# Product tiles made two at a time by one VectorE instruction in the last five layer passes

## What was changed

The four product buffers become one tensor, so that two neighbours can be written by one instruction. In the last five passes `two_products` makes tiles t and t+1 with one instruction of 4096 elements per partition; it waits until both buffers are free and raises `prod_ready` by 2 when both are written. In the layer-1 passes it waits for both tiles of x0 first. TensorE still contracts tile by tile. The last two tiles of the last pass stay single, the very last in two halves as before. The reductions that stood after a tile stand after the pair that begins with that tile.

```diff
-        prod = [sb(f"prod{r}", [P, SS, COLS]) for r in range(RING)]
+        prod_all = sb("prod_all", [P, RING, SS, COLS])
+        prod = [prod_all[:, r] for r in range(RING)]
...
+            def two_products(at, t, xr, yr):
+
+                dve.wait_ge(prod_used, at + 2 - RING)
+                x_t, rows_t = xr[:, t:t + 2, :], yr[:]
+                nc.vector.tensor_tensor(
+                    prod_all[:, t % RING:t % RING + 2],
+                    bass.AP(x_t.tensor, x_t.offset, [x_t.ap[0], [COLS, 2], [0, SS], [1, COLS]]),
+                    bass.AP(rows_t.tensor, rows_t.offset, [rows_t.ap[0], [0, 2], [COLS, SS], [1, COLS]]),
+                    ALU.mult).then_inc(prod_ready, 2)
+
...
+            def late_layer(p, n, between):
+
+                par, half = p % 2, p // 2
+                if n == 1:
+                    dve.wait_ge(yrep1_in[par], REPLICATED * filled(par, half))
+                else:
+                    dve.wait_ge(yrep2_in[par], REPLICATED * filled(par, half))
+                for t in range(0, TS if (n, p) != (2, PAIRS - 1) else TS - 2, 2):
+                    if n == 1:
+                        for of in (t, t + 1):
+                            dve.wait_ge(xrep_in[par][of], 16 * (half + 1))
+                        two_products(first1(p) + t, t, xrep[par], yrep1[par])
+                    else:
+                        two_products(first2(p) + t, t, xrep[par], yrep2[par])
...
-            for n in range(4, 7):
-                both_layers(ROUNDS, n)
+            both_layers(ROUNDS, 4)
             last = PAIRS - 1
-            layer2(ROUNDS, 6, {6: ((1, last),)})
-            dve.wait_ge(yrep2_in[1], REPLICATED * filled(1, last // 2))
-            for t in range(TS - 1):
-                products(first2(last) + t, t, xrep[1], yrep2[1])
-                if t == 2:
-                    reduce_d(2, last - 1)
+            layer2(ROUNDS, 4, {})
+            late_layer(last - 1, 1, {4: (last - 2,)})
+            late_layer(last - 2, 2, {})
+            late_layer(last, 1, {4: (last - 1,)})
+            late_layer(last - 1, 2, {4: ((1, last),)})
+            late_layer(last, 2, {2: ((2, last - 1),)})
+            products(first2(last) + TS - 2, TS - 2, xrep[1], yrep2[1])
```

## What the kernel has to compute

```python
e = jnp.stack([tbl_0[ids[:, 0]], ..., tbl_31[ids[:, 31]]], axis=1)      # 1024 x 32 x 16
x0 = xk = e
for W in (W0, W1, W2):              # W0 32 x 32 x 64, W1 and W2 32 x 64 x 64
    xk = jax.nn.relu(jnp.einsum('bmd,bhd,mhk->bkd', x0, xk, W))
    outs.append(jnp.sum(xk, axis=2))
h = jnp.concatenate([jnp.concatenate(outs, axis=1), dense_ctx], axis=1)
h = jnp.maximum(h @ W_top1 + b_top1, 0.0)
h = jnp.maximum(h @ W_top2 + b_top2, 0.0)
y = h @ W_top3
```

## Where the time went without the edit

| | |
|---|---|
| device time, median of 3 | 634.63 us |
| time of the profiled execution | 634.14 us |
| its span | 632.3 us |
| TensorE matmul busy | 611.8 us (97%) |
| VectorE busy | 594.9 us (94%) |
| GpSimd busy | 429.9 us (68%) |
| ScalarE busy | 114.4 us (18%) |
| product instructions of line 567 | 207, 457.7 us busy |
| granted TensorE clock | 1.0 |

### One profiled run, no edit

One profiled execution on the slowest core, in us unless ns is written; L12 is line 12 of the kernel. 1 busy time (PEld: TensorE's weight loads), 2 busy tenths in 40 slices (PEclk: granted clock), 3 DMA queues, 4 the chain that ended last, 5 costly groups with the idle time before them and its releaser, 6 DMA issues.

```text
span 632.3 us, 9633 instructions
## 1 busy us (share of the span) xinstructions
PE 611.8 (97%) x3785; PEld 262.4 (41%) x3788; DVE 594.9 (94%) x294; ACT 114.4 (18%) x193; POOL 429.9 (68%) x262
## 2 busy tenths in 40 slices
PE   6889999999999999999999999999999999998998
PEld 2545656554334333343334333433333433342443
DVE  1499999979999999999999999999999999999995
ACT  1302020311301203121211303012031211110101
POOL 5778788888888888888888888888888830000000
PEclk9999999999999999999999999999999999999999
DMA  6567436769448192753819266380936539091200
GB/s 196 162 168 233 112 112 216 236 182 322 99 110 306 19 317 91 220 196 99 314 18 338 70 201 219 104 310 8 312 106 210 205 86 326 6 348 58 68 13 0
DMA packets 61139, 106.18 MB, mean 168 GB/s; under 512 B 16305, under 2 KB 28449, under 8 KB 61106
## 3 DMA queue, kind: packets, MB, share of 16 engines
q1 hardware_dynamic: 35202, 73.48, 33.3%
q10 hardware_dynamic: 17712, 30.13, 16.0%
q0 software_dynamic: 8192, 2.11, 3.5%
HBM read 72.42 MB, written 2.10 MB: 118 GB/s over the span
## 4 chain that ended last, share of the span: by engine, by line
PE 70%; DVE 8%; issue 6%; ACTq 5%; DMA 4%; POOL 2%; SPq 2%; ACT 2%; DVEq 0%
PE banks L828 45%; PE banks L727 7%; PE banks L801 6%; ACTq L210 5%; PE banks L708 4%; DVE prod L567 4%; DVE prod L579 3%; POOL emb L239 2%; PE banks L847 2%; PE banks L738 2%; DMA yrep<-y_all 1%; PE banks L839 1%; DMA xrep<-x_scratch 1%; SPq L252 1%; ACT h L477 1%
## 5 line engine op out<-in xcount | busy, mean ns | idle before, releaser
L239 POOL DMA_INDIRECT emb<-in_table,rows_sb x256 | 428.9, 1675 | 78.0 <-issue 77.1
L567 DVE TENSOR_TENSOR prod<-xrep,yrep 128x2048 f32<-128x2048 f32 x207 | 457.7, 2283 | 3.6 <-DMA yrep<-y_all 3.1
L828 PE MATMUL banks<-prod,w_sb 128*64 128x512 f32 x1664 | 376.1, 595 | 3.9 <-DVE prod L567 2.4
L828 PEld LDWEIGHTS banks<-prod,w_sb 128*64 128x64 f32 x1664 | 116.1, 137 | 226.4 <-issue 200.8
L801 PE MATMUL banks<-prod,w_sb 128*64 128x256 f32 x768 | 87.8, 382 | 3.7 <-DVE prod L579 2.1
L397 ACT ACTIVATE squares<-banks 128x1024 f32<-128x1024 f32 x60 | 58.2, 1023 | 70.5 <-PE banks L708 70.5
L801 PEld LDWEIGHTS banks<-prod,w_sb 128*64 128x64 f32 x768 | 53.5, 137 | 37.2 <-issue 6.4
L579 DVE TENSOR_TENSOR prod<-xrep,banks 128x2048 f32<-128x2048 f32 x24 | 53.5, 2281 | 11.3 <-DMA xrep<-x_scratch 10.2
L727 PE MATMUL banks<-squares,w_sb 128*64 128x512 f32 (+1 forms) x272 | 63.7, 569 | 0.2 <-ACT squares L407 0.2
L579 DVE TENSOR_TENSOR prod<-xrep,yrep 128x2048 f32<-128x2048 f32 x24 | 53.6, 2286 | 1.9 <-DMA yrep<-y_all 1.2
L708 PE MATMUL banks<-emb,pick_sb 32*128 32x256 f32 (+1 forms) x544 | 36.7, 386 | 2.1 <-issue 0.9
(11 more groups left out here) (50 smaller groups left out, 104.4 us busy)
## 6 DMA issues: line engine op xcount, KB each, us to landing
xrep<-x_scratch SPq DMA_DIRECT2D x112, 512.0 KB, 6.9
yrep<-y_all ACTq DMA_DIRECT2D x102, 256.0 KB, 7.2
xrep<-x_scratch SPq DMA_DIRECT2D x32, 256.0 KB, 4.2
emb<-in_table,rows_sb POOLq DMA_INDIRECT x256
yrep<-y_all SPq DMA_DIRECT2D x16, 128.0 KB
x_scratch<-emb SPq DMA_DIRECT2D x52, 32.0 KB
w_sb<-in_w ACTq DMA_DIRECT2D x2, 512.0 KB, 7.2
yrep<-y_all ACTq DMA_DIRECT2D x8, 128.0 KB
```

The lines of the kernel that those rows point to most:

```text
L239: nc.gpsimd.indirect_dma_start(emb[slot][:, j * DIM:j * DIM + DIM], None, table, bass.IndirectOffsetOnAxis(ap=rows_sb[:, JS * p + j:JS * p ...
L567: nc.vector.tensor_tensor(prod[t % RING][:], xr[:, t:t + 1, :].to_broadcast([P, SS, COLS]), yr[:], ALU.mult).then_inc(prod_ready, 1)
L828: mm = nc.tensor.matmul(to[UNITS * c:UNITS * c + UNITS, :], w[:, t, s, :], prod[t % RING][:, s, HALF * c:HALF * c + HALF], start=(t == 0 a ...
```

## Measured

The kernel now needs 1.0% more time.

The changed kernel takes 641.23 us (median of six runs, 640.58 to 643.12) against 635.24 us before (median of six, 633.54 to 637.23): ratio 1.0102, 95% interval 1.0076 to 1.0128. That is 6.0 us slower. The forecast was 638.2 us with a range of 636.0 to 640.0: the side was right, the time lies outside the range.

A forecast was written before the change was run, and what follows sets the result against it. VectorE and TensorE were both taken as nearly full, the end hanging on VectorE too. Late hand-overs and buffer waits, against the saved overhead, summed to +3.6 us: 638.2 us, between 636.0 and 640.0.

The forecast's parts named there:

- The saving: In the late passes, one instruction less is worth about 0.07 us, 19 times, 1.4 us, only where VectorE is the limit.
- The first hand-over: First late pass: tile 0 comes as a pair at 534.6 us instead of 532.4, stalling TensorE 1.8 us.
- The waits for buffers: Layer-1 pass of the last pair: VectorE waits about 1 us for buffers; the pass ends 3.5 us later.
- The end: Last pass: loses again 0.4 us absorbed by the tower's matmuls; accumulator complete at about 628.0 instead of 624.4 us.
- The way to the other side: TensorE's waits between 575 and 586 us absorb the 1.8 us stall, buffers never hold VectorE: 633.5 us; no separate chance.

## Looking back

### Why the prediction was right in its side and wrong in its size

The kernel became 6.0 us slower (641.2 against 635.2 us), where 3.6 us more were forecast. The main cause is the pairing of tiles, in both directions between two engines that are both nearly full: TensorE gets the first tile of a pair only with the second, and VectorE may start a pair only when two of the four buffers are free. The kernels are compared by the stretch from a common mark, the last reduction of VectorE ahead of the changed passes, to the end. With single instructions and only this pairing the stretch took 135.3 us against 127.9 before; with the same layout of the buffers and a wait for each single tile it took 128.0. With the merged instruction it took 133.9: merging gives back 1.5 us of 7.4.

- **The saving.** Forecast: 0.07 us for each of 19 instructions, 1.4 us, where VectorE is the limit. This was right. Four pairs of tiles in a row take 17.42 us, 4.33 us from start to start, against 4.41 for two single tiles, so 0.08 us an instruction. Merging was worth 1.46 us between two profiles, with and without merged instructions under the same pairing, and about 1.1 us without a DMA that landed later in one of them. The Trainium skill, "Perfetto Trace Analysis", section "Optimizing Scalar/DVE Operations", puts the overhead of a VectorE instruction on SBUF at about 60 ns and says that larger operations can help where the engine is saturated, and that breaking instructions up may help where the engine isn't saturated but makes others wait. The trace is near the first figure, with 0.08 us; here VectorE is nearly saturated (94% busy) and makes TensorE wait as well, and the larger instruction with its paired waits lost more than it saved.

- **The first hand-over.** Forecast: the first late tile comes 2.2 us later, TensorE stalls 1.8 us, and carries it on. The mechanism was right, the size too small: the matmuls behind that tile start 2.49 us later (32.68 against 30.19 us behind the mark). TensorE waited 2.12 us, the tile that starts after a wait takes 1.94 us to its end where the next in a row adds 1.72, and VectorE began 0.3 us later for a DMA. The next pass and a half carried it unchanged (+2.52 us at its end).

- **The waits for buffers.** Forecast: VectorE waits about 1 us at layer 1 of the last pair, and that pass ends 3.5 us later. This is the step that failed, the term that was most mis-sized: the pass ends 5.06 us later (89.11 against 84.05 us behind the mark). The forecast had its last pair of tiles ready 2.0 us later than the last single tile; TensorE got it 3.35 us later, and then had two tiles to do and not one. VectorE had by then been held five times and not once, 0.84 + 0.25 + 0.70 + 0.24 + 1.32 = 3.35 us, and each held pair takes the whole 4.42 us and not 4.33, and each pair that TensorE waits for takes 3.65 us to its end, where two more tiles of a running stream add 5.32 - 1.89 = 3.43. A late release makes a late pair, and a late pair makes a late release: with single tiles the wait for two free buffers alone held VectorE up once, for 0.89 us, and together with the late hand-over VectorE was held for 0.77 + 0.59 + 1.84 = 3.2 us by this point.

- **The end.** Forecast: the tower's matmuls absorb 0.4 us, which the last pass loses again. Nothing was absorbed, and the last pass lost 0.87 us more: VectorE waited 0.46 us for the buffers of the pair ahead of it and 1.17 us for those of its first pair, and TensorE then stood 0.50 us until the second pair came. The forecast took the end as hanging on VectorE too; in both profiles TensorE's matmuls run with hardly a gap over the last five tiles (8.94 us before, 9.06 after), and ScalarE reads their sum 1.49 us after the last product before and 2.72 us after. With the last pass alone put back to single tiles, or with six buffers in the last three passes, the part behind layer 1 of the last pair took 43.8 and 43.7 us, as before (43.9), against 44.8.

- **The way to the other side**, that TensorE's later waits would take up the first stall and the buffers never hold VectorE up, did not come. TensorE waited 1.9 us in layer 1 of the last pair before, and 4.2 us after. These waits were no slack here: VectorE, which sets them, was itself held by TensorE's releases.

- **The halves.** With single tiles, the wait for two buffers alone cost 1.1 us (stretch 129.0 us), the late hand-over alone 4.05 us in an execution of which 1.6 us were a lowered TensorE clock, so about 2.5 us by estimate; both together 7.4 us, or 6.7 without a late DMA. The sum of the halves at full clock is 3.6 us, about half of the whole; by this estimate the rest is what they do to each other. The median times of the same kernels, 5.7, 1.6 and 7.4 us above before, add up without such a rest, but all four executions with the late hand-over alone had a mean clock below 1, and only two of the four with both halves.

What stays open: how much more than their sum the two halves cost at full clock, and how often an execution of the changed kernel meets the lowered clock at its first stall. Its own profile did not, three of the six experiments' did.

### What to carry to other kernels

Merging instructions saves a fixed small amount for each, but doubles what is handed over and halves the number of hand-overs that fit in the buffers; where producer and consumer are both nearly full, count the lead in hand-overs, not in tiles: with two pairs of buffers VectorE waited ahead of seven of its 19 pairs here, with four single buffers never. To test such a change cheaply, keep the old instructions and pair only the waits; to read it, take a mark ahead of the changed part; and to forecast it, count into the sum what each engine loses when it starts again after a wait.

### What the hardware showed that was not expected

**One stall of about 2.3 us can halve TensorE's clock, or not.** The first late hand-over stalls TensorE 2.12 to 2.63 us in the five kernels where it comes in a pair: the changed one, the two with single instructions and a late hand-over, the one with six buffers and the one with a single-tile last pass. In two of the profiles (the changed kernel, 2.12 us, and single instructions with both halves, 2.63 us) the granted clock stayed at 1.00; in three (2.39, 2.32 and 2.32 us) it fell behind the stall, to 0.53 in the lowest window of 2.5 us (single-tile last pass) and to 0.67 and 0.64 in two windows with the late hand-over alone, and in these the same work took 8.1 to 8.2 us and not 6.53. So a stall at this place costs 1.6 us more or less from one execution to another, and its length does not decide it: the longest of the five, 2.63 us, left the clock at 1.00. The two levels are 2.4 and 1.2 GHz, and values between are read as windows that hold some of each. The Trainium skill, "TensorE: Matmul & The Clock Gate", section "What's actually happening", has the same two levels and ties them to how busy the engine was recently. The trace agrees as far as the clock fell only behind a stall.

**Two profiles can differ by 3 us ahead of anything that the change touches.** The mark of layer 1 of pair 13 stands between 503.58 and 507.44 us in the eight profiles. In the changed kernel TensorE stood still for 2.53 us from 45.25 us on, ahead of pair sums of an early pair of the batch, and then ran with this clock (the number ahead of the last two of a window's row):

```profile
48.00:50.00 2.00, 2.00 (x20) 1.16 (x18) 2.00 (x2) 0.71 (x2) 1.70 (x2) 0.58 0.49 106
50.00:52.00 2.00, 2.00 (x14) 1.15 (x12) 2.00 (x2) 1.44 (x2) 1.69 (x2) 0.57 0.50 113
```

The matmuls at this place, in the changed kernel, before, and with single tiles and the late hand-over alone:

```profile
47.78 1.63 PE L739 MATMUL banks<-emb,pick_sb 32*128 32x256 f32 x16 [2.53 <-issue]
```

```profile
46.13 1.15 PE L708 MATMUL banks<-emb,pick_sb 32*128 32x256 f32 x16 [0.93 <-issue]
```

```profile
47.73 1.15 PE L737 MATMUL banks<-emb,pick_sb 32*128 32x256 f32 x16 [2.53 <-issue]
```

Before, the stop was 0.93 us and the clock 1.00. The next pair sums start at 54.10 us in the changed kernel and at 50.81 before, 3.3 us apart: that is as much as the whole difference ahead of the mark (3.1 us), half of it from the longer stop (2.53 against 0.93 us) and half from the clock (6.32 us from the first to the next pair sums against 4.68). What held TensorE in the stop the profiles don't show. With the late hand-over alone the stop was the same 2.53 us and the clock stayed at 1.00: the length of a stall does not decide it here either. The kernel with single tiles and single waits, which is equal to before from its mark on, ran between 634.1 and 641.3 us, with the clock over the run at 0.995 in three of its four longest. Differences of 1% in such a kernel need the stretch behind a mark, or many runs.
